# Masks, first values and router of a two-layer gated network on parts of TensorE's array; shifted rows of two tiles in one product

### What is the reference?

```python
def shift_token(t):                      # second half of the features comes from the row before
    t1, t2 = jnp.split(t, 2, axis=-1)
    t2 = jnp.pad(t2, ((0, 0), (1, 0), (0, 0)))[:, :-1]
    return jnp.concatenate([t1, t2], axis=-1)

def local_attention(q, k, v):            # windows of 64; 8 heads of 64
    ...
    bk, bv = (look_around(bk), look_around(bv))      # the window before, and the own one
    sim = jnp.einsum('bhwid,bhwjd->bhwij', bq, bk)
    mask = (i < j) | (i > j + WINDOW) | (j == -1)
    sim = jnp.where(mask, -jnp.finfo(sim.dtype).max, sim)
    attn = jax.nn.softmax(sim, axis=-1)
    out = jnp.einsum('bhwij,bhwjd->bhwid', attn, bv)

def _layer(x, ...):                      # twice
    h = shift_token(x)
    q, k, v = jnp.split(h @ wqkv, 3, axis=-1)
    ...                                  # norms, rotation, local_attention
    x = x + o @ wo
    h = shift_token(x)
    ...                                  # layer norm, gated feed-forward
    return x

x = L0_attn_x                            # (8, 256, 128)
xn = _layernorm(x)
x = x + _L0_attn_ref(xn, ...) * _silu(_L0_ffn_ref(xn, ...))        # scan; two of _layer
xn = _layernorm(x)
x = x + _L1_attn_ref(xn, ...) * _silu(_L1_ffn_ref(xn, ...))        # 16 heads; 16 experts, top 2
# the router of the experts: logits = xf @ router_w.T + router_b
```

### What does the change do?

The mask products, which were one of 128 rows by 128 columns of the array per bank, become two of 64 by 64 per bank, four in all on the array's four quarters; for the quarters where the rows of the mask and of the bank differ, copies of two masks with their halves swapped are made by four transfers at the start, and the first scores wait for these. The values of the first tile of a sequence, and the router, are computed in two halves of 64 output rows. The shift matrix is multiplied with two tiles in one product. The zeros that clear a scratch tensor are stored once and read four times. The scheduler's estimates and the order of items stay as they were.

```diff
+        swapped = [sb(f"swapped{k}", [P, 512], BF16) for k in range(2)]
...
-        zeros = sb("zeros", [P, 4 * D])
+        zeros = sb("zeros", [P, D])
...
             sp.wait_ge(pool_consts, POOL_CONSTS)
+            for m, v in zip(swapped, (mask0[0], mask1)):
+                for h in range(2):
+                    sp.dma_start(m[64 * h:64 * h + 64], v[64 - 64 * h:P - 64 * h]).then_inc(ld_masks, 16)
             for j in range(0, CT, 4):
                 sp.dma_start(XG3[j:j + 4].rearrange("j p d -> p j d"),
-                             zeros[:].rearrange("p (j d) -> p j d", j=4)).then_inc(zeroed, 16)
+                             zeros[:].unsqueeze(1).broadcast_to([P, 4, D])).then_inc(zeroed, 16)
...
                 for i in range(2):
                     pe.wait_ge(s_free.sem(n + i), s_free.reuse(hs, n + i))
-                    nc.tensor.matmul(Sb[i][:], identb[:], (mask0[0], mask1)[qt][:], start=True, stop=False,
-                                     skip_group_check=True)
+                    pe.sem_inc(pe_settled, 1)
+                    r = slice(64 * i, 64 * i + 64)
+                    for w in range(2):
+                        nc.tensor.matmul(Sb[i][64 * w:64 * w + 64, :], identb[r, r],
+                                         ((mask0[0], mask1)[qt] if w == i else swapped[qt])[r, :], start=True, stop=False,
+                                         skip_group_check=True)
...
                     head, o, p = 2 * s + i, slice(s * w, (s + 1) * w), PT[:, a % 2, s * P:(s + 1) * P]
-                    if qt == 0:
-                        last = mm(bank[:, o], p, VA[:, 2 * b, head, :])
-                    else:
-                        mm(bank[0:64, o], p[:, 0:64], VC[:, b, head, :])
-                        last = mm(bank[64:P, o], p[:, 64:P], VA[:, 2 * b + 1, head, :])
+                    mm(bank[0:64, o], p[:, 0:64], VC[:, b, head, :] if qt else VA[:, 2 * b, head, :])
+                    last = mm(bank[64:P, o], p[:, 64:P], VA[:, 2 * b + qt, head, :])
...
                     if kind == "S":
                         l, b, qt = of
+                        if sec is FIRST:
+                            pe.wait_ge(ld_masks, 16 * 4)
...
                     if kind == "sh":
-                        mm(bank[:, 0:64], shift[:], XC[:, 2 * b, 64:D])
-                        mm(bank[:, 64:128], shift[:], XC[:, 2 * b + 1, 64:D], True, False)
-                        mm(bank[:, 64:128], carry[:], XC[:, 2 * b, 64:D], False, True).then_inc(m_full.sem(sec.M[item]), 1)
+                        nc.tensor.matmul(bank[:, 0:128].rearrange("p (t d) -> p t d", t=2), shift[:],
+                                         XC[:, 2 * b:2 * b + 2, 64:D], start=True, stop=False, skip_group_check=True)
+                        nc.tensor.matmul(bank[:, 64:128], carry[:], XC[:, 2 * b, 64:D], start=False, stop=True,
+                                         skip_group_check=True).then_inc(m_full.sem(sec.M[item]), 1)
...
                         for t in range(GT):
-                            last = mm(bank[:, t * E:(t + 1) * E], XN1T[:, t * P:(t + 1) * P], RWT[:])
+                            for h in range(2):
+                                tokens = slice(t * P + 64 * h, t * P + 64 * h + 64)
+                                last = mm(bank[64 * h:64 * h + 64, t * E:(t + 1) * E], XN1T[:, tokens], RWT[:])
```

More of the change, by code:

```diff
@@ L631, in gated_layers @@
         ld_gb = sem("ld_gb")
+        ld_masks, pe_settled = sem("ld_masks"), sem("pe_settled")
         zeroed, scattered = sem("zeroed"), sem("scattered")
```

### Where does the old version spend its time?

One profiled execution on the slowest core, in us unless ns is written; L12 is line 12 of the kernel. 1 busy time (PEld: TensorE's weight loads), 2 busy tenths in 40 slices (PEclk: granted clock), 3 DMA queues, 4 the chain that ended last, 5 costly groups with the idle time before them and its releaser, 6 DMA issues.

```text
span 953.1 us, 19999 instructions
## 1 busy us (share of the span) xinstructions
PE 735.7 (77%) x7031; PEld 549.8 (58%) x7031; DVE 632.8 (66%) x1521; ACT 499.2 (52%) x896; POOL 391.9 (41%) x470
## 2 busy tenths in 40 slices
PE   2588787499798985897989859988897599598840
PEld 1356465267666763576667636765585367498830
DVE  2675774578476855794768558857775489366655
ACT  1354555355657653456576536455644176387721
POOL 4460641661151316511514167015500427548880
PEclk9799999889899998898999989999999599999985
DMA  5700000000000000000000000000000245222104
GB/s 152 206 1 1 1 1 1 1 1 2 2 1 1 2 1 1 2 2 1 1 1 2 1 1 1 1 1 1 2 2 1 83 119 183 83 62 82 60 37 140
DMA packets 41963, 29.70 MB, mean 31 GB/s; under 512 B 7570, under 2 KB 39308, under 8 KB 41612
## 3 DMA queue, kind: packets, MB, share of 16 engines
q1 hardware_dynamic: 39308, 23.18, 8.4%
q0 software_dynamic: 2560, 5.25, 1.5%
HBM read 18.98 MB, written 9.44 MB: 30 GB/s over the span
## 4 chain that ended last, share of the span: by engine, by line
PE 38%; DVE 22%; POOL 14%; issue 13%; ACT 8%; POOLq 2%; DMA 1%; SPq 1%; DVEq 1%; ACTq 0%
PE psM L782 18%; DVE arena L1457 5%; ACT arena L1132 5%; PE psS L812 3%; PE psS L851 3%; PE psT L821 3%; DVE PR L1349 3%; PE psO L782 3%; POOL yt_scratch L1826 3%; POOL RS L1782 3%; POOL xg_scratch L1854 2%; DVE arena L1448 2%; POOL arena L1800 2%; POOL arena L1803 2%; POOLq L1856 2%
## 5 line engine op out<-in xcount | busy, mean ns | idle before, releaser
L782 PE MATMUL psM<-arena 128*128 128x128 f32 (+7 forms) x1168 | 270.0, 377 | 47.7 <-DVE arena L1457 26.5
L1132 ACT ACTIVATE arena<-psT 128x512 f32<-128x512 f32 (+2 forms) x296 | 149.9, 530 | 131.2 <-PE psT L821 40.6
L782 PEld LDWEIGHTS psM<-arena 128*128 128x128 f32 (+5 forms) x1168 | 160.9, 195 | 100.1 <-DVE arena L1457 40.4
L1132 ACT ACTIVATE arena<-psM 128x512 f32<-128x512 f32 (+2 forms) x168 | 88.5, 542 | 124.0 <-PE psM L782 123.1
L1343 DVE TENSOR_REDUCE MX<-psS 128x4 f32<-128x512 f32 (+1 forms) x160 | 102.7, 684 | 64.7 <-PE psS L812 36.4
L1781 POOL TENSOR_SCALAR RS<-MV 128x2 f32<-128x2 f32 x56 | 13.5, 241 | 290.3 <-DVE MV L1490 205.6
L1800 POOL TENSOR_TENSOR arena<-arena,powm 128x8 f32<-128x8 f32 x64 | 109.1, 1705 | 5.3
L1132 ACT ACTIVATE PR<-PR 128x512 f32<-128x512 f32 x160 | 93.5, 626 | 26.6 <-DVE PR L1349 26.4
L821 PE MATMUL psT<-ident,PR 128*128 128x128 f32 x640 | 93.5, 279 | 13.0 <-ACT arena L1132 8.1
L1349 DVE TENSOR_TENSOR PR<-psS,MX 128x512 f32<-128x512 f32 x160 | 102.2, 680 | 0.0
L821 PEld LDWEIGHTS psT<-ident,PR 128*128 128x128 f32 x640 | 73.0, 143 | 38.7 <-issue 29.8
(11 more groups left out here) (196 smaller groups left out, 1220.7 us busy)
## 6 DMA issues: line engine op xcount, KB each, us to landing
arena<-in_L_ffn_w SPq DMA_DIRECT2D x50, 128.0 KB, 2.3
xg_scratch<-zeros SPq DMA_DIRECT2D x12, 256.0 KB, 4.1
arena<-xg_scratch SPq DMA_DIRECT2D x12, 256.0 KB, 2.8
arena<-yt_scratch SPq DMA_DIRECT2D x4, 512.0 KB, 5.3
arena<-in_L_ffn_wqkv SPq DMA_DIRECT2D x2, 768.0 KB, 4.8
arena<-in_L_ffn_ln_g SPq DMA_DIRECT2D x1, 1024.0 KB, 5.8
arena<-in_L_ffn_ln_b SPq DMA_DIRECT2D x1, 1024.0 KB, 10.5
out<-arena SPq DMA_DIRECT2D x4, 256.0 KB, 2.2
```

The lines of the kernel that those rows point to most:

```text
L782: return nc.tensor.matmul(o, lhsT, rhs, start=start, stop=stop)
L1132: return nc.scalar.activation(o, i, f, **kw)
```

### How long did it take before?

| what | value |
|---|---|
| time, median of 3 | 951.63 us (951.27 to 952.19) |
| the profiled execution's own time | 955.14 us |
| its span in the trace | 953.1 us |
| TensorE, products (PE) | 735.7 us, 77% of the span, 7031 instructions |
| TensorE, weight loads (PEld) | 549.8 us, 58% |
| VectorE (DVE) | 632.8 us, 66% |
| ScalarE (ACT) | 499.2 us, 52% |
| GpSimd (POOL) | 391.9 us, 41% |

### What happened to the run time?

Change in run time: -1.6%.

The changed kernel takes 937.09 us (median of eight, 934.41 to 940.53) against 952.58 us (951.27 to 955.79) for the kernel before, run beside it: 15.5 us less, a ratio of 0.984 with a 95% interval of 0.982 to 0.986. The profiled execution of the changed kernel took 934.98 us. That is 20.2 us under the profiled execution of before (955.14 us), so the two traces lie somewhat further apart than the medians do, and lengths taken from them are to be read with that in mind.

A forecast was written before the change was run, and what follows sets the result against it. TensorE was taken to bound the loop; 11.8 + 7 + 4 + 2 = about 25 us off it, of which 11 us on the path, gave 940.5 us, range 930 to 949 us.

The forecast's parts named there:

- Values: In the loop, the first tile's full-width value products reach the rate of the second tile's halves: 11.8 us less on TensorE.
- Masks: Four quarter products per score item replace two full ones: 7 us off TensorE, nothing won where the second bank awaits VectorE.
- Shifted rows and router: Three shift products become two, 4 us off TensorE; the router's 7.5 us may lose 2 us.
- The share that reaches the end: Of about 25 us off TensorE, somewhat under half lies on the path, from its 38% chain share: 11 us.
- The clock as the rival: A less full TensorE gets a lower granted clock in the loop: 19 us more, ending near 959 us; chance of slower 0.06.
- The new transfers: Four small loads of swapped masks ahead of the first scores cost at most a microsecond or two, once.

### Why was the prediction right, and which term was off?

The main cause of the gain of 15.5 us (952.58 to 937.09 us): TensorE is the engine that sets the length of the three later turns, and its busy time fell by 22.8 us, 735.7 to 712.9 us, while every other engine kept its work. About 4 us of these are the clock's, by an estimate: the engine was busy at the lower of its two clock levels (1.2 GHz) for 76.7 us instead of 87.3 us. Its idle time in the second turn stayed the same (29.8 and 29.9 us); over eight kernels with different parts of the change it lies between 29.1 and 31.3 us there, while the turn's length goes from 181.3 to 188.1 us. With the change in the three later turns alone the kernel took 939.4 us against 953.9 us, nearly the whole gain.

The prediction said that the kernel is bound by TensorE in the loop and that the time would fall to about 940.5 us. That mechanism and the direction held. That the time came within 3.4 us is in part luck: the work taken off TensorE was counted somewhat too high, the share of it that reaches the end much too low, and the two go against each other. Step by step:

- *Values.* It was said that the first tile's values would come down to the rate that the second tile's halves already had, 11.8 us less. The rows show 12.5 us less (32.0 and 20.2 us to 39.7 us). The Trainium skill, "TensorE: Matmul & The Clock Gate", Part 3 on packing small matmuls, says that products on different tiles of the array can run at once; the trace agrees, with 19.5 us for 512 records where 256 full ones took 32.0 us. But the rows overlap with their neighbours, and the halves less than the full products did: from the start of the product ahead to the start of the product behind, all values together take 8.5 us less, 6.4 us of it in the three later turns. With the values alone in halves the kernel took 949.2 us against 952.8 us, 3.6 us less (2.1 to 5.0 us), and they brought about 5 us on top of the other parts. In the trace with the values alone TensorE's total did not fall (735.7 and 735.8 us), and the engine was busy at the lower clock level for 12.2 us longer, by an estimate a loss of about 4 us; whether the halves bring that about is open.
- *Masks.* 7 us were counted off TensorE, on the ground that nothing would be won where the second of the two banks that a score item fills still waits for VectorE. The size is near: TensorE's work on the score banks fell by 8.9 us, and with the masks alone on quarters the kernel took 946.6 us, 6.2 us less, the largest single share. The ground held in part. Before, the second mask started more than 0.4 us after the first in 8 of the 32 score items. In one of these that stayed late, the scores end 1.27 us after the bank is free instead of 1.42 us, so 0.15 us is won; where both banks are free it is 0.34 us, since the scores start 0.25 us after the first mask instead of 0.53 us. Of these 0.28 us, 0.21 us come from the second mask, which started 0.22 us after the first and now starts within 0.01 us of it. The Trainium skill, "TensorEngine Tiling (Array Packing)", Key Properties, says that a change of the tiling mode drains the engine; the masks now have the mode of the scores behind them, so the rest fits with that, but no run here shows the drain by itself.
- *Shifted rows and router.* 4 and 2 us were counted; the rows lost 3.1 us (shift with carry) and 3.3 us (router). These two parts alone gave 948.2 us, 4.6 us less.
- *The share that reaches the end.* This is the term that was mis-sized. About 25 us were to come off TensorE and somewhat under half of it off the kernel, 11 us, by the engine's share of the chain over the span, 38%. Off TensorE came 22.8 us, and off the kernel 15.5 us by the medians, 0.68 of it, and 20.1 us by the spans of the two traces, 0.88. The share of the whole span mixes stages with different limits. In the three later turns TensorE did 19.7 us less in all and the turns became 17.8 us shorter, nine tenths; the rest was to become waits, and the engine's idle time there grew by only 1.9 us. In the first turn it did 2.9 us less and the turn became 1.45 us shorter, with TensorE idle for 65 us of it and the chain going through GpSimd's norms and rotation; the part behind the turns moved by 0.8 us.
- *The clock as the rival.* It was feared that a TensorE that is less full would be granted a lower clock, for 959 us. For the whole change this did not come: ten executions show 0.911 to 0.922, and the kernel before 0.910 to 0.922 in the 28 executions beside the experiments. It came in small with the values alone, 0.907 to 0.914.
- *The new transfers.* A microsecond or two was allowed for them, once. No cost is seen. They had landed by about 36 us, and the first masks start at 37.41 us instead of 37.07 us, in both kernels when ScalarE has copied what it has to; in the trace with the values alone, which has no such transfers, they start at 38.28 us.

### What carries over to other kernels?

Ask of each stage how much the engine is idle there, and not of the whole span how large its share of the chain is: where an engine's idle time is waiting that stays the same, work taken off it shortens the stage one to one, and in a stage whose chain runs through another engine much less of it arrives. Size a part not by the busy time of its rows but from the start of the product ahead of it to the start of the product behind it: a short product in front of a group that needs it, such as a mask, costs up to the start of that group and can bring more than its own rows show (the mask rows lost 4.4 us, the score banks 8.9 us), and products that overlap with their neighbours can bring less (the values, 8.5 us for 12.5 us). Then look at how long the engine was busy at the lower clock level.

### What was not expected of the hardware?

The granted clock differs between executions of one and the same kernel, and in the changed kernel the time goes with it. Of ten executions of the changed kernel the four at 0.919 to 0.922 took 934.4 to 935.6 us, and the six at 0.911 to 0.915 took 935.9 to 940.5 us, about 3 us more in the mean (938.1 against 935.1 us). In the kernel before the two hang together less: two executions at 0.920 took 948.5 and 955.0 us. A scatter of 3 us is as much as one of the four parts is worth, so a part of this size is not read from the spans of two traces.

Nor was it expected that products in halves start later behind their neighbours: behind the same four transpositions full products of the values began 0.44 us after the first of these, halves 0.53 us after it. With the smaller overlap at the other end this took a third off what the rows had lost (8.5 us for 12.5 us).
